# Slot reads inside K's rotation, float16 up-projections, and a reordered tail in a fused cross-attention and feed-forward kernel

**Profiler page.** How to read it: one execution, slowest core, us unless ns; L and a number is a source line. 1 busy time by engine, 2 the same in 40 slices (tenths; PEclk the granted TensorE clock), 3 DMA queues, 4 the chain that set the end, 5 groups by cost and what they waited for, 6 DMA issues and landing times.

```text
span 1080.4 us, 18834 instructions
## 1 busy us (share of the span) xinstructions
PE 1045.0 (97%) x7598; PEld 555.2 (51%) x7598; DVE 873.3 (81%) x1300; ACT 383.2 (35%) x685; POOL 463.1 (43%) x389
## 2 busy tenths in 40 slices
PE   8999999999999999999999999999999999999985
PEld 6555555455555555445555555544555545555542
DVE  6999887777888878777777787878878888978783
ACT  4565332233334333223333333223333323332352
POOL 4674534433344443443434444444333453353442
PEclk9999999999999999999999999999999999999995
DMA  9101210111111210111111111012120000000003
GB/s 372 59 22 55 69 36 30 46 45 45 35 45 35 69 45 22 44 45 46 45 35 45 36 44 46 21 45 69 45 81 12 20 21 21 10 12 20 21 13 144
DMA packets 45863, 53.25 MB, mean 49 GB/s; under 512 B 3793, under 2 KB 37201, under 8 KB 45137
## 3 DMA queue, kind: packets, MB, share of 16 engines
q1 hardware_dynamic: 44768, 50.54, 14.3%
q10 hardware_dynamic: 1008, 1.52, 0.4%
HBM read 47.58 MB, written 4.46 MB: 48 GB/s over the span
## 4 chain that ended last, share of the span: by engine, by line
PE 79%; DVE 12%; issue 2%; DMA 2%; ACT 2%; POOL 1%; SPq 0%; ACTq 0%; DVEq 0%
PE proj_ps L386 40%; PE out_ps L386 26%; PE pv_ps L457 4%; PE score_ps L435 4%; DVE rot_s L1431 3%; PE score_ps L443 2%; DVE rot_c L1436 1%; DVE rot_c L1428 1%; DVE attn L1397 1%; PE proj_ps L650 1%; DMA rden<-rden_d 1%; DMA m_u<-mask_t_dram 1%; DMA rden_d<-rden_c 1%; DVE xT L1423 1%; DVE rden_c L1470 1%
## 5 line engine op out<-in xcount | busy, mean ns | idle before, releaser
L386 PE MATMUL out_ps<-w,attn 128*128 128x512 f16 x1536 | 352.2, 379 | 1.0 <-DVE x_res L1490 1.0
L386 PE MATMUL proj_ps<-xT,w 128*128 128x512 f16 x1524 | 350.6, 380 | 2.0 <-DVE rden L1431 1.1
L386 PEld LDWEIGHTS out_ps<-w,attn 128*128 128x128 f16 x1536 | 149.6, 98 | 180.8 <-issue 3.1
L386 PEld LDWEIGHTS proj_ps<-xT,w 128*128 128x128 f16 x1524 | 141.7, 98 | 177.9 <-issue 18.4
L1234 POOL TENSOR_TENSOR qT<-rot_c,qT 128x512 f16<-128x512 f32 x128 | 149.2, 1165 | 144.7 <-ACT qT L908 144.7
L1428 DVE TENSOR_TENSOR rot_c<-proj_ps,cos_q 128x512 f32<-128x512 f32 x128 | 87.8, 686 | 127.6 <-PE proj_ps L386 127.4
L1431 DVE TENSOR_TENSOR rot_s<-proj_ps,sin_q 64x512 f32<-64x512 f32 x256 | 176.1, 688 | 3.4
L1280 POOL TENSOR_TENSOR e<-e,mask 128x512 f32<-128x512 f32 x64 | 81.0, 1290 | 219.3 <-ACT e L1033 219.3
L924 ACT CAST prob<-e 128x512 f16<-128x512 f32 x64 | 39.6, 618 | 339.8 <-POOL e L1285 339.8
L1285 POOL TENSOR_TENSOR e<-e,rden 128x512 f32<-128x512 f32 x64 | 81.0, 1266 | 182.4 <-DMA rden<-rden_d 182.4
L1436 DVE TENSOR_TENSOR rot_c<-rot_c,rot_s 128x512 f32<-128x512 f32 x155 | 140.0, 903 | 5.4
(11 more groups left out here) (241 smaller groups left out, 880.6 us busy)
## 6 DMA issues: line engine op xcount, KB each, us to landing
w_raw<-weights_dram SPq DMA_DIRECT2D x28, 640.0 KB, 4.0
rden<-rden_d SPq DMA_DIRECT2D x128, 128.0 KB, 2.9
out_dram<-x_res SPq DMA_DIRECT2D x15, 256.0 KB, 2.0
x_res<-x_dram SPq DMA_DIRECT2D x3, 1024.0 KB, 18.0
w<-weights_dram SPq DMA_DIRECT2D x2, 640.0 KB, 12.1
cT<-ctx_t_dram SPq DMA_DIRECT2D x4, 256.0 KB, 5.0
x_res<-x_dram ACTq DMA_DIRECT2D x4, 256.0 KB, 5.4
cT<-ctx_t_dram SPq DMA_DIRECT2D x1, 1024.0 KB, 12.8
```

The lines of the kernel that those rows point to most:

```text
L386: last = nc.tensor.matmul(out_ap, a, b, start=i == 0, stop=i == len(terms) - 1)
```

**Old kernel.**

| what | value |
|---|---|
| time, median of 3 runs | 1084.05 us (1081.15 to 1084.5) |
| the profiled execution: its time, its span | 1082.21 us, 1080.4 us |
| TensorE busy | 1045.0 us, 97% |
| VectorE busy | 873.3 us, 81% |
| GpSimd busy | 463.1 us, 43% |
| ScalarE busy | 383.2 us, 35% |
| granted TensorE clock, mean of the span | 0.986 |

**Reference program.**

```python
# x [32, 64, 512], ctx [32, 64, 512]: 2048 tokens; 32 query heads, 8 KV heads of 128
x = x + attention(layernorm(x), ctx, ctx, mask) @ Wo     # rope, 30*tanh(l/30), softmax over 64 keys
h = layernorm(x)
query = h @ Wq.T                                         # 64
scores = (query @ Wr.T) @ (aux_keys @ Wr.T).T / sqrt(48) + log_rel   # 128 slots
w = softmax over the top 8 slots of (query @ aux_keys.T / 8 + log_rel)
aux_out = w @ aux_values @ Wvd.T @ Wvu.T                 # down to 32, up to 512
var = variance(h); log_var = log1p(var)
u = clip(0.5 * log_var / (mean(log_var) + 1e-6)
         + 2.5 * sigmoid(gelu(h @ Wu1.T + bu1) @ Wu2.T + bu2), 0, 5)
gate = sigmoid(gate_w1 * clip((u - 0.5) / 1.5, 0, 1) + gate_bias); gate = 0 where gate < 0.05
out = x + h + (gate * aux_out)      # the hidden state of the second part is h
```

**Patch.** The change has these parts. (1) In the bodies that carry a first feed-forward stage, the reads of the slot products come between the products and the sum of K's rotation. (2) The up-projection's operands are split into float16 high and low parts (three passes) instead of one float32 matmul, and tiles are paired (0, 2), (1, 3) within a group. (3) Group 2 is normalised by ScalarE. (4) In the tail, the weight transposes and the learned products of group 2 come after the last output projection, the gelu and the learned products of group 3 are done in halves, its residual goes from GpSimd to ScalarE in another form (x * scale + shift), and the up-projections, finishing steps and stores have a new order. (5) Constant matmuls are put at five places of the tail's tensor queue, two of them with ten.

```diff
-WARM_UP, HOLD_SCORE, HOLD_VALUES = 30, 12, 14
+WARM_UP, HOLD_SCORE, HOLD_VALUES, HOLD_TAIL = 30, 12, 14, 5
 # tensor queue
-            def up_projection(g, pair, banks):
-                for i in range(2):
-                    p = 2 * pair + i
-                    rows = slice(p * VB, (p + 1) * VB)
-                    last = nc.tensor.matmul(banks[i][:, :], dT[rows, g, :], up[rows, :], start=True, stop=True)
+            def up_projection(tiles, banks):
+                for i, (a, b) in enumerate(PASSES):
+                    for t, bank in zip(tiles, banks):
+                        g, p = divmod(t, TPG)
+                        rows = slice(p * VB, (p + 1) * VB)
+                        last = nc.tensor.matmul(bank[:, :], dT[rows, a, g, :], up16[rows, b * HID:(b + 1) * HID],
+                                                start=i == 0, stop=i == len(PASSES) - 1)
                 return last
...
             here = weights_of(n)
-            for p in range(3):
+            for p in range(TPG):
                 project_o(n, here, p)
-            transpose_weights(g, proj_ps[0])
-            learned_part(g, score_ps[0])
-            project_o(n, here, 3)
...
             late_hidden(0, pv_ps)
-            slot_down(g - 1, proj_ps[1])
+            learned_part(g - 1, score_ps[0])
+            transpose_weights(g - 1, proj_ps[0])
             late_query(0, HIGH)
             pe.wait_ge(learned_ok, g)
             late_uncertainty(0, HIGH)
             late_query(0, LOW).then_inc(query_ps, 1)
-            late_uncertainty(0, LOW)
+            late_uncertainty(0, LOW).then_inc(unc_ps, 1)
+            keep_warm(HOLD_TAIL, proj_ps[1])
             pe.wait_ge(lv_ok, 1)
-            pe.wait_ge(down_ok, g)
             nc.tensor.matmul(proj_ps[1][:, 0:1], ones_m[:, :], lvs[:, 0:1], start=True, stop=True).then_inc(mean_ps, 1)
+            late_slots(0)
             pe.wait_ge(o_added, TPG * BODIES)
+            keep_warm(HOLD_TAIL, out_ps[0])
             late_hidden(1, out_ps)
-            late_slots(0)
+            keep_warm(HOLD_TAIL, score_ps[1], PAIR)
+            slot_down(g - 1, proj_ps[0])
             late_query(1, HIGH)
             late_query(1, LOW).then_inc(query_ps, 1)
+            late_slots(1)
             late_uncertainty(1, HIGH)
             late_uncertainty(1, LOW).then_inc(unc_ps, 1)
-            late_slots(1)
+            pe.wait_ge(up_lo, 1)
+            pe.wait_ge(down_lo, NG - 2)
+            early_up(0, out_ps)
             pe.wait_ge(mean_ok, 1)
-            early_up(0)
+            pe.wait_ge(down_lo, NG - 1)
+            early_up(1, proj_ps)
+            pe.wait_ge(logit_ok, DONE_PAIRS + 1)
+            keep_warm(2 * HOLD_TAIL, pv_ps[0])
             late_transpose(0)
-            early_up(1)
+            late_learned(0)
             late_down(0)
-            pe.wait_ge(down_ok, BEFORE_ONE + 1)
-            up_projection(g, 0, out_ps).then_inc(late_up, 1)
-            early_up(2)
-            learned_part(g, score_ps[0])
+            pe.wait_ge(gated, 2)
+            early_up(2, out_ps)
+            pe.wait_ge(logit_ok, DONE_PAIRS + 2)
+            keep_warm(2 * HOLD_TAIL, pv_ps[1])
             late_transpose(1)
+            late_learned(1)
             late_down(1)
-            early_up(3)
-            pe.wait_ge(down_ok, BEFORE_ONE + 2)
-            up_projection(g, 1, pv_ps).then_inc(late_up, 1)
-            early_up(4)
-            early_up(5)
+            pe.wait_ge(gated, 4)
+            early_up(3, proj_ps)
+            pe.wait_ge(gated, 6)
+            late_up_projection(0, out_ps)
+            late_up_projection(1, pv_ps)
+            pe.wait_ge(gated, 8)
+            early_up(4, proj_ps)
+            pe.wait_ge(result, 2)
+            early_up(5, proj_ps)
 # scalar queue: group 2's normalisation, group 3's residual
+            for p in range(TPG):
+                nc.scalar.activation(xn[:, p, :], x_res[:, TPG * g + p, :], ACT.Identity,
+                                     bias=shift_h[:, p:p + 1], scale=rstd[:, p:p + 1]).then_inc(h_ok, 1)
...
+                    nc.scalar.activation(x_res[:, t, :], x_res[:, t, :], ACT.Identity, bias=shift_h[:, p:p + 1],
+                                         scale=scale_h[:, p:p + 1]).then_inc(h_res, 1)
 # vector queue: K's rotation, low parts, the halves of the tail, the end
-            def rotate_k(m):
+            def rotate_k(m, between=None):
...
                 rotate_products(...).then_inc(k_read, 1)
+                if between is not None:
+                    logits(between, pv_ps)
+                    routing_scores(between, pv_ps)
                 if m > 0:
                     dve.wait_ge(k_read, m + 1)
                     rotate_sum(k_rot_pair(m)).then_inc(k_rot, 1)
...
+            def down_low(g, bank):
+                dve.wait_ge(down_ok, g + 1)
+                minus(dT[:, 1, g, :], bank[:, 0:P], DOWN_SCALE, dT[:, 0, g, :]).then_inc(down_lo, 1)
...
+            late_routes(0)
             late_hidden_low(1, out_ps)
-            late_choose(0)
-            gelu_argument(g)
-            late_choose(1)
-            gelu(g)
+            late_replace(0)
+            late_keep(0)
+            down_low(g - 1, proj_ps[0])
+            late_routes(1)
+            late_gelu_argument(0)
+            late_replace(1)
+            late_gelu(0)
+            late_keep(1)
+            late_gelu_argument(1)
+            late_down_low(0)
...
-            for i, t in enumerate(FINISHED):      # 8 to 11, then 12 to 15
...
+            finish_pair(4)
+            for t in range(TILES - TPG, TILES):
+                dve.wait_ge(late_up, (t - TILES + TPG) // 2 + 1)
+                finish(t, late_values[t % TPG])
+            finish_pair(5)
```

More of the change, by code:

```diff
@@ L73 @@
 F_RR = F_S + 3
-F_VU = F_RR + BOT
-F_STAY = F_VU + HID
+F_STAY = F_RR + BOT
 F_AV = F_STAY
 F_VD = F_AV + KC * SLOTS
-F_COLS = F_VD + KC * VB
+F_VU = F_VD + KC * VB
+F_COLS = F_VU + HID
+DOWN_SCALE = 2.0**2
+UP_OUT = 1.0 / (DOWN_SCALE * FFN_SCALE)
 PAIR = 2 * P
@@ L148, in xattn_ffn_kernel @@
         EARLY, LATE = slice(0, TILES - TPG), slice(TILES - TPG, TILES)
-        SHARED = range(0, TILES - 2 * TPG)
-        FINISHED = range(TILES - 2 * TPG, TILES)
+        PAIRS = [(TPG * g + j, TPG * g + j + 2) for g in range(NG - 1) for j in range(2)]
+        SHARED = [t for pair in PAIRS[0:4] for t in pair]
+        FINISHED = [*PAIRS[4], *range(TILES - TPG, TILES), *PAIRS[5]]
         fw16 = sb("fw16", [P, 2, F_LR], F16)
@@ L370, in store, with store_shared, store_finished @@
                 sp.dma_start(out[tile * P:(tile + 1) * P, :], x_res[:, tile, :]).then_inc(stored, 16)
[L372 to L377, removed]
+            def store_shared(tiles):
+                for i in tiles:
+                    sp.wait_ge(shared_result, i + 1)
+                    store(SHARED[i])
+            def store_finished(tiles):
+                for i in tiles:
+                    sp.wait_ge(result, i + 1)
+                    store(FINISHED[i])
+            store_shared(range(0, 6))
+            store_finished((0, 1))
+            store_shared((6, 7))
+            store_finished(range(2, 6))
             sp.wait_ge(stored, 16 * TILES)
@@ L721, in body @@
                 if second is not None:
-                    pe.wait_ge(down_ok, second + 1)
+                    pe.wait_ge(down_lo, second + 1)
                 if sets_up:
@@ L798, in late_uncertainty @@
             def late_uncertainty(half, terms):
-                return late_products(score_ps[0][:, half * PAIR:(half + 1) * PAIR], F_U1, UNC, half, terms)
+                return late_products(score_ps[half][:, 0:PAIR], F_U1, UNC, half, terms)
             def late_slots(half):
-                pe.wait_ge(query_ok, BEFORE_ONE + half + 1)
+                pe.wait_ge(query_ok, DONE + half + 1)
                 rows = slice(half * BOT, (half + 1) * BOT)
@@ L809, in late_transpose @@
             def late_transpose(half):
-                pe.wait_ge(logit_ok, BEFORE_TWO + half + 1)
-                pe.wait_ge(slot_exp, BEFORE_FOUR + 2 * half + 2)
+                pe.wait_ge(logit_ok, DONE_PAIRS + half + 1)
+                pe.wait_ge(slot_exp, DONE_TILES + 2 * half + 2)
                 for i in range(2):
@@ L817, in late_down @@
             def late_down(half):
-                pe.wait_ge(wT_ok, BEFORE_ONE + half + 1)
+                pe.wait_ge(wT_ok, DONE + half + 1)
                 for i in range(2):
@@ L823, in late_down, with late_learned, early_up, late_up_projection @@
                 last.then_inc(down_ps, 1)
[L825 to L833, removed]
+            def late_learned(half):
+                pe.wait_ge(gelu_ok, DONE + half + 1)
+                for i in range(2):
+                    at = half * PAIR + i * P
+                    last = nc.tensor.matmul(score_ps[half][:, i:i + 1], z[:, at:at + P], fw[:, F_U2:F_U2 + 1],
+                                            start=True, stop=True)
+                last.then_inc(learned_ps, 1)
```

(86 more changed lines are left out.)

133 lines of the change are left out of this document (75 added, 58 removed).

**After the run.** The edit saved 0.6% of the run time.

The changed kernel takes 1076.65 us (median of 4, 1076.17 to 1077.26) against 1083.57 us for the kernel before beside it. The ratio is 0.994, 95% interval 0.9922 to 0.9957: 6 to 7 us faster, and the forecast was 1074 us with a range of 1067 to 1080. The profiled execution took 1076.17 us, its span is 1074.4 us against 1080.4.

The account below looks back on a forecast made before the run. TensorE bounds the kernel until the last body, then a four-engine dependency chain, later at half clock. Gains 1.8 + 1.2 + 1.5 + 3 + 4 = 11.5 us, less about 1.5 for VectorE, give 10 us: 1074 us, range 1067 to 1080.

Parts of the forecast that it names:

- The slot reads end a wait of 1.8 us and cause none: Bodies: reading the slots ahead of the K sum ends TensorE's 1.8 us wait, with no new wait from the later sum.
- the slower case: Tail constants and halved VectorE steps land on the chain, clock falls, late K sum delays three bodies: 1088 us; chance slower 0.04.
- Moving the weight transposes and learned products frees 1.2 us: Tail: this work leaves the place ahead of the last output projection, which it held for 1.2 us.
- The second half's normalisation gets 1.5 us shorter: Tail: normalisation took 2.57 us beside GpSimd's residual, the first half's 0.99; moving the residual to ScalarE gains 1.5 us.
- The 35 constant matmuls cost 4.6 us, mostly inside waits: Tail: about 0.13 us each at full clock, 4.6 us in all, mostly inside waits.
- The last gate's tanh comes 3 us earlier: Tail: with the gelu halved and learned products ahead of four up-projections, the tanh at 1064.18 comes about 3 us earlier.
- From the tanh to the end 16.2 us become 12.2, as the finishing order changes: Tail: four finished tiles hide the last up-projection pair, and pairs cost half if the clock stays up; gain 4 us.
- A cost of 1.5 us on VectorE: Tail: extra low-part subtractions and split steps in VectorE's queue, the longest there, take about 1.5 us off the gain.

**Why the prediction was right in its range and not in its terms.**

The changed kernel took 1076.65 us, 6 to 7 us less than before. The main cause is the new order of the tail, worth 6 us; the bodies gave 2 to 3 us more, and the constant matmuls lost some 3 us of it.

- **The bodies, 2 to 3 us.** Two pieces of work left the place in VectorE's queue where TensorE waited for what comes behind them. With the slot reads put back the stretch from about 825 us to the start of the last output projections took 196.8 us instead of 195.2 to 195.7, and the kernel 1078.15 us; with group 2's normalisation put back on VectorE the stretch took 196.6 us, and the kernel 1079.45 us. In the kernel before the stretch was 197.5 to 198.1 us.
- **The tail without its constant matmuls, 6 us.** From the start of the last output projections to the end the kernel took 57.6 us before and 51.3 us with the change but no constant matmuls. Of these 6.3 us, 2.6 come ahead of the tanh of the last gate (41.4 us became 38.8), 2.9 between the tanh and the first finishing step (5.9 became 3.0) and 0.9 behind it. The profiles show where the time went; which part of the new order brings it no run isolates.
- **The constant matmuls, 3 us lost.** With them the tail is 54.7 us in the changed kernel's profile (53.7 to 54.1 us where the second group of ten ran at full clock or the tens were left out). Without all 35 of them the kernel took 1073.23 us, against 1076.65.

Step by step:

*The slot reads end a wait of 1.8 us and cause none.* The wait is gone, and so is its twin in the other body (two bodies have this stage outside the last, not three as the slower case said), 3.4 us together. But a new wait of 0.9 to 1.1 us for the low part of attn stands 4.6 us later in each body. Net 1.2 to 1.7 us: the size was about right, for the wrong reason.

*Moving the weight transposes and learned products frees 1.2 us.* They were moved in a queue whose only gap from the last projections to 1043.8 us is one of 0.8 us right behind them, so the work was only done later. With them put back the kernel took 1077.11 us, the same, and the tail was 0.6 us longer at most.

*The second half's normalisation gets 1.5 us shorter.* It did: 2.57 us became 0.99, and the 1.51 us that TensorE waited for it before are gone. But the tiles were then ready at 1035.2 us and TensorE transposed them at 1039.9, behind ten of the constant matmuls. Without the constants the transposes came 0.9 us earlier than before, counted from the last output projections, instead of 1.1 us later, as the moved products and the first half's slot products (1.13 us) now stand ahead of them. So this term and the one of 1.2 us together made at most 0.9 us there, and 0.7 us at the next late weight transposes (27.7 us against 28.4).

*The 35 constant matmuls cost 4.6 us, mostly inside waits.* This is the step that failed most, and it makes the difference between the 10 us forecast and the 6 to 7 measured. Both halves of it were wrong. The price: a float32 constant matmul is two instructions in the profile, and five of them took 1.12 us at full clock, 0.22 us each and not 0.13, so all 35 are 7.8 us. The place: the three groups of five and the second of the two groups of ten stood on the chain of the changed kernel's profile with 7.6 us (1.12 + 1.31 + 1.12 + 4.03, the last at half clock). The kernel without them is 3.4 us faster (1073.23 us; by the ratios to the kernel before, 0.9915 against 0.994, it is 2.7 us). The groups of five are the costly ones: they stand in a part of the queue where TensorE had work ready. With only the two groups of ten taken away the kernel took 1077.58 us, no gain. What they were worth for the clock: with them it was granted at 1.00 for most of the way to 1063 us (in this profile with a fall to 0.50 around 1055), without them at 0.50 from 1052 us. With them the tanh of the last gate followed its transposes in 4.7 to 4.8 us, without the groups of ten in 5.2 us: 0.4 us.

*The last gate's tanh comes 3 us earlier.* In the span it came 2.15 us earlier, but 0.9 us later counted from the last output projections (42.3 against 41.4 us). Without the constants it was 38.8, so 2.6 us earlier: the size was about right and the constants took it back. That the halved gelu and the moved learned products are what brings it no run isolates. Moving only the second late transposes ahead of two up-projection pairs in the kernel before gave nothing (1081.73 against 1082.25 us), as the tanh waits in ScalarE's own queue behind the gating of a pair.

*From the tanh to the end 16.2 us become 12.2, as the finishing order changes.* They became 12.4: the size was right, by luck. The mechanism was not: with the old finishing order alone put back they were 12.7 us and the kernel took 1076.6 us, the same. What went is the way from the tanh to the first finishing step, 5.9 us before and 2.9 after: before, three pairs of up-projections at half clock (5.6 us) stood in it, now one (1.4 us). That two of them could move ahead of the gate rests on the whole new queue (two bank pairs for the early pairs, halves of the gelu, the order on ScalarE). Which part of that is decisive no run here isolates. The shorter float16 passes are a small part at most: with each pair made ten matmuls long (2.22 us at half clock, where a float32 pair has 2.08) the kernel took 1076.84 us. The pair on the chain took only 1.25 us in that run, at full clock, so it does not show what a pair of 2.08 us would cost there; an estimate from the changed kernel's 1.38 us is 0.7 us.

*A cost of 1.5 us on VectorE.* No run isolates it. VectorE is busy for 871.0 us against 873.3, and it waits for others at most points of the late tail.

So the sum came out 3 us too high, by the constant matmuls (2.7 to 3.4 us). That the rest of it nearly fits is luck: two terms of 1.2 and 1.5 us that brought 0.7 to 0.9 together were covered by a gain that was not in the sum, ScalarE's normalisation of group 2 (1 to 1.5 us of the stretch before the tail), and by the 1.5 us taken off for VectorE, of which no run shows anything.

**What to carry to other kernels.**

Place filler matmuls only where the trace shows TensorE idle after the change, and price the granted clock by what stands on the chain behind the place where it falls: here the filler cost 3 us and a full clock gave back 0.4. A wait that ends because its work moved up an in-order queue comes back partly at the next thing in that queue, so count the net per body and not the wait. And before a term is given to a step that gets shorter, look whether its consumer would still be waiting for it in the new queue: here TensorE had waited 1.51 us for the normalised tiles, and then had other work ahead of them.

**What the runs showed of the hardware.**

Small VectorE operations took three to seven times as long while GpSimd worked on a tile. The timeline of the changed kernel, VectorE's operation in a free stretch and then beside GpSimd's:

```profile
1043.78 0.42 DVE L1894 TENSOR_TENSOR xT<-xT 128x256 f32<-128x256 f32 x1
...
1051.78 2.75 POOL L1473 TENSOR_TENSOR x_res<-x_res,cT 128x512 f32<-128x512 f32 x2 [0.40 <-ACT cT L1242]
1052.04 1.37 DVE L1894 TENSOR_TENSOR xT<-xT 128x256 f32<-128x256 f32 x1
...
1060.10 1.16 DVE L1973 TENSOR_SCALAR gate<-gate 128x4 f32<-128x4 f32 x1
```

The last line is 128 by 4 elements, where its neighbours take 0.17 us; it ends at 1061.26, as GpSimd's addition does (1058.75 + 2.49 = 1061.24). The Trainium skill, "SBUF — State Buffer", section "SBUF: two separate sides", says that the two engines share a port pair as an exclusive lock, held for a whole instruction, for VectorE's operations in a two-port mode, or with two inputs in SBUF where the GpSimd operation reads SBUF, as its additions here do. The trace agrees: the operation at 1052.04 ends at 1053.41, shortly behind the first of GpSimd's two additions (2.75 us for both from 1051.78). Such a block stands on the chain of the last gate in the changed kernel.

The stores limit the very end. From 1067 to 1073 us the DMA engines were busy at 1.02 and moved 380 GB/s, 256 KB in about 0.7 us, the same as one finishing step of VectorE (0.70 us). With the faster finish the last two stores landed 3.6 us after issue (median), against 2.2 for the last one before. And with the old finishing order, where VectorE ended 1.7 us later behind the first finishing step, the end came only 0.3 us later behind the tanh.

ScalarE's table load before the gates' tanh took 1.28 us, and the activation behind it began at once (load at 1042.77, tanh at 1044.06; the copy ahead of it ended at 1042.75). The Trainium skill, "ScalarE: Activation LUTs", section "What ACT_TABLE_LOAD costs", puts a switch at 1283 ns and a drain of about 1380 ns more; the first number agrees with the trace, and of a drain no idle time shows here.
